# Two quantising passes of a gated MLP with linear attention: VectorE's long operations laid between its short ones, and TensorE's turns moved

**Trace summary.** How to read it: one execution, slowest core, us unless ns; L and a number is a source line. 1 busy time by engine, 2 the same in 40 slices (tenths; PEclk the granted TensorE clock), 3 DMA queues, 4 the chain that set the end, 5 groups by cost and what they waited for, 6 DMA issues and landing times.

```text
span 1970.8 us, 33673 instructions; the slowest of 8 cores (1960.8 to 1970.8 us)
## 1 busy us (share of the span) xinstructions
PE 1692.0 (86%) x9837; PEld 852.2 (43%) x10016; DVE 1532.3 (78%) x2712; ACT 791.3 (40%) x1202; POOL 643.5 (33%) x522
## 2 busy tenths in 40 slices
PE   1688888888893699899998999889999899998998
PEld 1333343433441344444444444444444444444444
DVE  7588898888972788787887778887787877887874
ACT  3355555555551233333333333333333333333332
POOL 6345455555542122232222222223222232222322
PEclk9899899999997799999999999999999999999999
DMA  9644444344327011121111211111111112111211
GB/s 206 154 117 144 135 140 133 122 150 149 101 80 199 28 47 49 44 71 53 44 49 44 68 56 44 49 44 60 60 49 48 45 59 64 45 49 44 69 45 38
DMA packets 147764, 157.51 MB, mean 80 GB/s; under 512 B 95617, under 2 KB 116097, under 8 KB 147330
## 3 DMA queue, kind: packets, MB, share of 16 engines
q1 hardware_dynamic: 140162, 146.95, 24.6%
q0 software_dynamic: 7424, 8.40, 2.9%
HBM read 124.40 MB, written 39.32 MB: 83 GB/s over the span
## 4 chain that ended last, share of the span: by engine, by line
DVE 27%; PE 24%; issue 11%; POOL 2%; SPq 2%; DMA 2%; ACT 1%; DVEq 1%; ACTq 0%; POOLq 0%
PE psG L1029 6%; PE psH L1035 6%; DVE bsc L858 6%; PE psD L1074 5%; PE psD L1119 4%; DVE hs L873 4%; DVE hs L852 3%; DVE bsc L861 3%; DVE brs L864 3%; DVE xf L873 2%; DVE hs L875 2%; SPq L769 2%; POOL xq L804 2%; DVE hs L866 1%; DVE xf L875 1%
## 5 line engine op out<-in xcount | busy, mean ns | idle before, releaser
L804 POOL TENSOR_TENSOR hq<-hs,bsc 128x512 bf16<-128x512 f32 x192 | 189.1, 985 | 782.0 <-DVE hs L875 767.1
L1029 PE MATMUL psG<-wgT,xqT 128*128 128x512 bf16 (+1 forms) x1472 | 333.3, 365 | 7.0 <-ACT hs L962 2.2
L1035 PE MATMUL psH<-wuT,xqT 128*128 128x512 bf16 (+1 forms) x1505 | 335.6, 362 | 1.6
L1074 PE MATMUL psD<-wdT,hqT 128*128 128x512 bf16 x1375 | 324.0, 380 | 1.8
L954 ACT ACTIVATE zz<-hs 128x512 bf16<-128x512 f32 x192 | 114.0, 594 | 386.8 <-DVE hs L866 386.7
L1035 PEld LDWEIGHTS psH<-wuT,xqT 128*128 128x128 bf16 x1536 | 151.0, 98 | 155.4 <-issue 1.9
L1029 PEld LDWEIGHTS psG<-wgT,xqT 128*128 128x128 bf16 x1536 | 150.2, 100 | 156.4 <-issue 14.2
L852 DVE TENSOR_TENSOR hs<-hs,psH 128x512 f32<-128x512 f32 x192 | 123.2, 642 | 109.5 <-PE psH L1035 78.8
L309 POOL TENSOR_TENSOR ws<-ws,brs 128x1024 f32<-128x1024 f32 (+1 forms) x68 | 131.2, 1930 | 180.4 <-DVE ws L403 173.0
L1074 PEld LDWEIGHTS psD<-wdT,hqT 128*128 128x128 bf16 x1408 | 131.4, 98 | 129.5 <-issue 1.3
L1119 PE MATMUL psD<-wP,xam 128*128 128x512 bf16 x512 | 154.6, 457 | 25.8 <-ACT xam L982 25.8
(11 more groups left out here) (92 smaller groups left out, 2569.3 us busy)
## 6 DMA issues: line engine op xcount, KB each, us to landing
x_sb<-x SPq DMA_DIRECT2D x32, 512.0 KB, 4.0
xf<-x SPq DMA_DIRECT2D x32, 512.0 KB, 4.4
xres<-x SPq DMA_DIRECT2D x32, 512.0 KB, 3.5
out<-xres SPq DMA_DIRECT2D x64, 256.0 KB, 2.0
ws<-wg SPq DMA_DIRECT2D x22, 512.0 KB, 3.7
ws<-wu SPq DMA_DIRECT2D x22, 512.0 KB, 3.8
ws<-wd SPq DMA_DIRECT2D x16, 512.0 KB, 4.5
xnT_d<-xnT SPq DMA_DIRECT2D x8, 1024.0 KB, 6.7
```

The costliest lines, as they stand in the source:

```text
L804: e.tensor_tensor(dst.rearrange("p (b k) -> p b k", k=16), source(n).rearrange("p (b k) -> p b k", k=16), bsc2[:, n % 4, 0:nb].unsqueeze(2 ...
L1029: mm = e.matmul(psG[m % 2][:, 0:w], xqT[:, j % 2, kc, :], wgT[:, kc, s0:s0 + w], start=(kc == 0), stop=(kc == KC - 1))
L1035: mm = e.matmul(psH[m % 2][:, 0:w], xqT[:, j % 2, kc, :], wuT[:, kc, s0:s0 + w], start=(kc == 0), stop=(kc == KC - 1))
L1074: mm = e.matmul(psD[:, 512 * h:512 * h + 512], hqT[:, m % 4, c, :], wdT[:, gk, 512 * h:512 * h + 512], start=(gk == 0), stop=(gk == DC - 1))
```

**Old kernel.**

| What | us |
|---|---|
| median of 3 runs | 1980.08 (1974.97 to 2081.51) |
| profiled execution | 1972.53, span of its slowest core 1970.8 |
| TensorE, VectorE busy, of the span | 1692.0, 1532.3 |
| ScalarE, GpSimd busy, of the span | 791.3, 643.5 |
| first K product; last Q product of pass 1 | 49.9; 596.1 |
| first turn of pass 2 | 618.0 |
| VectorE waits for x tile 4 at the start of the slots | 18.22, until 67.44 |
| TensorE waits for wP before the bias sum of pass 2 | 7.31, until 640.59 |
| spacing of the 32 tiles of pass 2 (ACT L989, 705.7 to 1960.5) | 1254.8 / 31 = 40.5 |
| 8 products of the projection (PE L1119), and the ones row behind them | 1.89 and 0.38 |

**Task.**

```python
def fp4_quant_dequant(x):              # blocks of 16 along the last dim
    scale = maximum(max(abs(xb)) / 6.0, 1e-12)
    return _GRID[searchsorted(_MID, abs(xb / scale))] * sign(xb) * scale
def fp4_linear(x, w):
    return fp4_quant_dequant(x) @ fp4_quant_dequant(w).T

xn = layernorm(x)                      # x (16, 2048, 1024) float32
# linear attention, 16 heads of 64
q = elu(xn @ Wq.T) + 1; k = elu(xn @ Wk.T) + 1; v = xn @ Wv.T
attn = (q @ (k^T v)) / maximum(q . sum(k), 1e-6)
s = (attn + conv3(xn, conv_w, conv_b)) @ Wp.T + bp
h = silu(fp4_linear(xn, w_gate)) * fp4_linear(xn, w_up)   # 2816 wide
out = x + s * silu(fp4_linear(h, w_down))
```

**Modification.** Pass 1: one weight task instead of four ahead of the slots, so 67 of 68 stand in the slots. VectorE takes the block maxima of task w+3 at the end of a slot and makes the scale and reciprocal at the start of the next. The shift of x's statistics stands between the two grid passes, and the block maxima between the two steps of the moments. GpSimd makes the product two tasks ahead, behind the output of the current one. An x tile is turned and evacuated three slots after its moments were begun, not two.

Pass 2: on VectorE the first grid pass of the job before stands between the block maxima and the scale of this job, and the second grid pass behind this job's product; a round of the attention's division is split in the same way. ScalarE takes the absolute values of the x jobs a segment later. TensorE runs both halves of the projection ahead of the turn of x, and the bias sum stands at segment 4 of tile 0 instead of segment 2. Two buffers swap places for the bias row's low part, and semaphores replace a counter.

```diff
-        LEAD = max(4, NW - (NSLOT - 4))
+        LEAD = max(1, NW - (NSLOT - 4))
...
-                turns.append(("x", tile_of(s - 2)))
+            if tile_of(s - 3) is not None:
+                turns.append(("x", tile_of(s - 3)))
             if task_of(s - 1) is not None:
...
                         deviation(n)
                     if n < LEAD:
                         product(n)
-                        if n:
-                            output(n - 1)
+                    if 0 < n <= LEAD:
+                        output(n - 1)
                 product(LEAD)
-                output(LEAD - 1)
+                if LEAD >= GT:
+                    output(LEAD - 1)
+                product(LEAD + 1)
                 for s in range(NSLOT):
                     g, sp = divmod(s, 12)
                     w = task_of(s)
                     if w is not None:
-
-                        e.wait_ge(wback, w + 1)
-                        if w + 1 < NW:
-                            product(w + 1)
                         output(w)
+                        if w + 2 < NW:
+                            product(w + 2)
                     if tile_of(s) is not None:
                         deviation(tile_of(s))
...
-                def front(w):
+                def scales(w):
                     sw = tasks[w][3]
                     nb = sw // 16
-                    e.wait_ge(w_in[w % 4], 16 * (w // 4 + 1))
-                    s_.up(e.tensor_reduce(bsc[:, w % 4, 0:nb],
-                                          ws[:, w % 4, 0:sw].rearrange("p (b k) -> p b k", k=16),
-                                          AX.X, ALU.max, apply_absolute_value=True))
-                    e.wait_ge(s_.sem, s_.n)
-                    s_.up(e.tensor_scalar(bsc[:, w % 4, 0:nb], bsc[:, w % 4, 0:nb], 1.0 / 6.0, 1e-12,
-                                          ALU.mult, ALU.max))
-                    e.wait_ge(s_.sem, s_.n)
+                    e.wait_ge(wmost, w + 1)
+                    e.tensor_scalar(bsc[:, w % 4, 0:nb], bsc[:, w % 4, 0:nb], 1.0 / 6.0, 1e-12,
+                                    ALU.mult, ALU.max).then_inc(wscaled, 1)
+                    e.wait_ge(wscaled, w + 1)
+                    if w >= 2:
+                        e.wait_ge(wy, w - 1)
                     e.reciprocal(brs[:, w % 2, 0:nb], bsc[:, w % 4, 0:nb]).then_inc(wfront, 1)
 
-                def back(w):
+                def maxima(w, i):
+
+
+                    if i is not None:
+                        part(i)
+                    if w is not None:
+                        sw = tasks[w][3]
+                        nb = sw // 16
+                        e.wait_ge(w_in[w % 4], 16 * (w // 4 + 1))
+                        e.tensor_reduce(bsc[:, w % 4, 0:nb],
+                                        ws[:, w % 4, 0:sw].rearrange("p (b k) -> p b k", k=16),
+                                        AX.X, ALU.max, apply_absolute_value=True).then_inc(wmost, 1)
+                    if i is not None:
+                        gather(i)
+                        variance(i)
+
...
+                def grid_up(w):
                     sw = tasks[w][3]
                     y, z = ws[:, w % 4, 0:sw], wz[:, 0:sw]
                     e.wait_ge(wabs, w + 1)
-                    s_.up(e.scalar_tensor_tensor(y, z, FLOOR, y, ALU.max, ALU.add))
-                    e.wait_ge(s_.sem, s_.n)
+                    e.scalar_tensor_tensor(y, z, FLOOR, y, ALU.max, ALU.add).then_inc(wraised, 1)
+
+                def grid_down(w):
+                    sw = tasks[w][3]
+                    y, z = ws[:, w % 4, 0:sw], wz[:, 0:sw]
+                    e.wait_ge(wraised, w + 1)
                     e.scalar_tensor_tensor(y, z, FLOOR, y, ALU.max, ALU.subtract,
                                            reverse1=True).then_inc(wback, 1)
...
                 for n in range(max(LEAD, GT)):
-                    if n < GT:
-                        moments(n)
-                    if n < LEAD:
-                        front(n)
+                    front(n if n < LEAD else None, n if n < GT else None)
+                    if 0 < n <= LEAD:
+                        grid_up(n - 1)
                     if n < GT:
                         shift(n)
-                    if 0 < n < LEAD + 1:
-                        back(n - 1)
+                    if 0 < n <= LEAD:
+                        grid_down(n - 1)
                 front(LEAD)
-                back(LEAD - 1)
+                if LEAD >= GT:
+                    grid_up(LEAD - 1)
                 front(LEAD + 1)
+                if LEAD >= GT:
+                    grid_down(LEAD - 1)
+                front(LEAD + 2)
                 for s in range(NSLOT):
-                    g, sp = divmod(s, 12)
-                    w = task_of(s)
+                    w, i = task_of(s), tile_of(s)
+                    if task_of(s - 1) is not None and task_of(s - 1) + 3 < NW:
+                        scales(task_of(s - 1) + 3)
                     if w is not None:
-                        back(w)
+                        grid_up(w)
                     if tile_of(s - 1) is not None:
                         shift(tile_of(s - 1))
+                    if w is not None:
+                        grid_down(w)
                     if s:
-                        leave(s - 1)
-                    if w is not None and w + 2 < NW:
-                        front(w + 2)
-                    if tile_of(s) is not None:
-                        moments(tile_of(s))
-                leave(NSLOT - 1)
+                        leave(s - 1, 0)
+                        leave(s - 1, 1)
+                    maxima(w + 3 if w is not None and w + 3 < NW else None, i)
+                leave(NSLOT - 1, 0)
+                leave(NSLOT - 1, 1)
...
-                evac_w(LEAD - 1)
+                if LEAD >= GT:
+                    evac_w(LEAD - 1)
                 for s in range(NSLOT):
                     g, sp = divmod(s, 12)
                     if s:
                         leave(s - 1)
-                    if tile_of(s - 2) is not None:
-                        evac_x(tile_of(s - 2))
+                    if tile_of(s - 3) is not None:
+                        evac_x(tile_of(s - 3))
...
+            def step(n, b=None, rest=None):
+
+
                 w = width(n)
...
-                s_.up(e.tensor_reduce(bsc2[:, n % 4, 0:nb], blk3, AX.X, ALU.max,
-                                      apply_absolute_value=True))
-                e.wait_ge(s_.sem, s_.n)
-                s_.up(e.tensor_scalar(bsc2[:, n % 4, 0:nb], bsc2[:, n % 4, 0:nb], 1.0 / 6.0, 1e-12,
-                                      ALU.mult, ALU.max))
-                e.wait_ge(s_.sem, s_.n)
-                s_.up(e.reciprocal(brs2[:, n % 2, 0:nb], bsc2[:, n % 4, 0:nb]))
-                e.wait_ge(s_.sem, s_.n)
+                e.tensor_reduce(bsc2[:, n % 4, 0:nb], blk3, AX.X, ALU.max,
+                                apply_absolute_value=True).then_inc(most, 1)
+                if b is not None:
+                    grid_up(b)
+                e.wait_ge(most, n + 1)
+                e.tensor_scalar(bsc2[:, n % 4, 0:nb], bsc2[:, n % 4, 0:nb], 1.0 / 6.0, 1e-12,
+                                ALU.mult, ALU.max).then_inc(scaled, 1)
+                if rest is not None:
+                    attend_max(*rest)
+                e.wait_ge(scaled, n + 1)
+                e.reciprocal(brs2[:, n % 2, 0:nb], bsc2[:, n % 4, 0:nb]).then_inc(recip, 1)
+                e.wait_ge(recip, n + 1)
                 e.tensor_tensor(blk3, blk3, brs2[:, n % 2, 0:nb].unsqueeze(2).broadcast_to([P, nb, 16]),
                                 ALU.mult).then_inc(prod, 1)
-
-            def back(n):
-                w = width(n)
-                y, z = source(n), zz[:, n % 2, 0:w]
-                e.wait_ge(absd, n + 1)
-                s_.up(e.scalar_tensor_tensor(y, z, FLOOR, y, ALU.max, ALU.add))
-                e.wait_ge(s_.sem, s_.n)
-                e.scalar_tensor_tensor(y, z, FLOOR, y, ALU.max, ALU.subtract,
-                                       reverse1=True).then_inc(grid, 1)
-
-            def attend(j, r):
-                p0, m = AR[r]
-                e.wait_ge(at_mm, 3 * j + r + 1)
-                s_.up(e.tensor_scalar(rden[:, p0:p0 + m, :], pair(0, m)[:, :, 128:130], 1e-6, None, ALU.max))
-                e.wait_ge(s_.sem, s_.n)
-                s_.up(e.reciprocal(rden[:, p0:p0 + m, :], rden[:, p0:p0 + m, :]))
-                e.wait_ge(s_.sem, s_.n)
-                if r == 0 and j:
-                    e.wait_ge(mix, 2 * j)
-                elif r == 0:
-                    e.wait_ge(bp_in, 32)
-                e.tensor_tensor(att[:, p0 * P:(p0 + m) * P].rearrange("p (a h q) -> p a h q", h=2, q=HD),
-                                pair(0, m)[:, :, 0:128].rearrange("p a (h q) -> p a h q", q=HD),
-                                rden[:, p0:p0 + m, :].unsqueeze(3).broadcast_to([P, m, 2, HD]),
-                                ALU.mult).then_inc(at_up, 1)
```

(155 more changed lines are left out.)

3 lines of the change are left out of this document (1 added, 2 removed).

**Forecast.** TensorE was taken to bind the second pass, which sets most of the time, and VectorE the first. Savings of 56 + 20 + 7 = 83 us took 1980 to about 1897, stated as 1900 us, range 1862 to 1945.

**Effect.** The kernel now needs 6.0% less time.

The changed kernel takes 1859.6 us (median of 4 runs, 1854.24 to 1934.35). In the slowest of the four, one half of the chip's cores had a lower granted clock, and such runs are left out of every ratio. Against the runs of the kernel before on the same chip the ratio is 0.9395, 95% interval 0.9347 to 0.9442. That is 6% faster; the forecast was 1900 us, and the measured time lies 2.4 us under the lower end of its range.

The account below looks back on a forecast made before the run.

Parts of the forecast that it names:

- In the second pass TensorE binds: Pass 2, 32 tiles, sets most of the time; TensorE binds there, busy 276 of 300 us against VectorE's 236.
- the 56 us: Pass 2: the projection's second half ahead of the turn of x removes most of TensorE's 68.7 us wait for xq.
- The xam wait stays: Pass 2: TensorE's 24.9 us wait for xam before the projection was expected to remain.
- VectorE can follow: Pass 2: independent work fills VectorE's idle gaps, 12.4 and 9.5 us in 600 us, about 1.5 us per 40.5 us tile.
- The danger named: Pass 2: VectorE waits 1 us for absolute values on half of each tile's eight jobs; 128 us lost, time 2025 us.
- 35 us won in the slots: Pass 1: turning x a slot later removes most of TensorE's wait for normalised x, 30.7 us in 430 us.
- 15 us lost to three more weight tasks: Pass 1: three more weight tasks in the slots cost about 5 us of VectorE each, leaving 20 us net.
- the start: Start of pass 1: bound by loads, so three fewer weight tasks there give little.
- 7 us were forecast for the bias sum: Between the passes: the bias sum moves behind more gate work and the 7.3 us wait for wP goes.
- The small scale of pass 1: Pass 1: took 1093 ns; a slot later it still meets GpSimd's two operations, so no gain was counted.

Follow-up runs that it names:

- four lead tasks: The whole change with four weight tasks ahead of the slots again and 64 in them; ratio to the kernel before 0.9368 (0.9351 to 0.9384).

**Why the prediction was right in its sign and missed its mechanism.**

What made the kernel faster is mostly pass 2, 79.2 of 113.5 us, and there it was two things. First, the projection's products came back to the full clock. Second, TensorE's standing fell from 93.3 to 55.1 us over the 31 tile steps, and that took two of the three new orders together: VectorE's (its long grid passes between its short operations) and ScalarE's (the absolute values of x a segment later). TensorE's own new order (both halves of the projection ahead of the turn of x), on which the forecast was built, added nothing to them. Over the 31 tile steps of each kernel:

| Kernel | us a tile | TensorE's waits, us | projection's 496 products, us |
|---|---|---|---|
| before | 40.5 | 93.3 | 150.8 |
| VectorE's order alone | 39.5 | 93.2 | 117.9 |
| TensorE's order alone | 39.6 | 92.4 | 121.8 |
| ScalarE's order alone | 40.6 | 91.5 | 151.4 |
| ScalarE's and TensorE's | 39.4 | 90.6 | 117.2 |
| whole change without ScalarE's | 39.6 | 98.1 | 120.1 |
| whole change without TensorE's | 37.7 | 44.0 | 120.0 |
| whole change | 37.9 | 55.1 | 117.2 |
| whole change, four lead tasks | 37.7 | 50.0 | 117.2 |

The last column falls by about 30 us as soon as VectorE's or TensorE's order is changed, and it falls only once; the two orders that gain 1.0 and 0.85 us a tile alone gain 0.9 together. The waits stay at 91 to 98 us until VectorE's and ScalarE's orders are both there. Of the 79.2 us, 38.2 are waits of TensorE, 33.6 the projection's products and 2.3 the ones rows behind them. This is a count of TensorE's time. It does not show what held the waits near 92 us in five kernels, nor whether VectorE's order alone gained by the clock or by VectorE's own time. No run had VectorE's and ScalarE's orders and nothing else.

How the two orders work together is read from the waits. Before, ScalarE took the absolute values of a job of the next x ahead of the next gate, and stood 230.2 us for VectorE to bring them, with the gate, the evacuation of the turned hq and that of xam behind it. VectorE needed its operations and their gaps, some 37 us of a 40.5 us tile (40.5 less 3.2 us of waits for other engines; an estimate). So each of the two engines stood for the other. With VectorE's order alone, it waited 157.0 us for gates where it had waited 11.4 us, and ScalarE still stood 191.7 us for x. With ScalarE's order alone the kernel took 0.999 of the time before. With all of the change but TensorE's order it took 0.937 of it. With all but ScalarE's order it took 0.9705, and VectorE waited for gates 120 times, 162.6 us; in the whole change it is 60 times:

```profile
DVE hs L947 <- ACT hs L1034: 113.6, 60, 4.6
```

Point by point:

- "In the second pass TensorE binds" was the step that failed, with the 56 us that the forecast drew from it. TensorE was the busiest engine, 276 of 300 us, but what it waited for only moved when it alone was reordered. With both halves of the projection ahead of the turn of x and nothing else changed, its wait for xq fell from 68.7 to 9.0 us and 43.2 us of waits for att came up. Its waits in all stayed the same over the 31 steps (93.3 to 92.4 us), and the gain was 0.85 us a tile (26 us in 31 steps), about what the projection's products took less. With that order taken out of the whole change, the time did not get worse: 0.937 (0.935 to 0.939), against 0.9395 (0.935 to 0.944) for the whole and 0.937 for the whole with four lead tasks, which ran on the same chip. The 56 us had the size of a wait that did vanish, but not its worth.
- "The xam wait stays" failed. It went from 24.9 to 0.9 us, because ScalarE no longer stood for x ahead of the evacuation. With ScalarE's old order in the changed kernel it is 29.8 us. The forecast named ScalarE's move only as a danger and gave it no term in the sum; it is what ended this wait.
- "VectorE can follow", with about 1.5 us a tile of gaps filled, had the mechanism and counted it as no gain. The gaps ahead of the scale and the second grid pass did go to 0. With VectorE's order missing the tile is 1.5 us longer.
- The slow products were not in the forecast: the projection's 512 products took 154.6 us before and 120.9 us after, 33.7 us of TensorE's time.
- The danger named, that the first grid pass would wait for absolute values that queue on ScalarE, did not come about. VectorE waits 0.2 us in all for ScalarE's absolute values in pass 2. Its waits are for the gate, 113.6 us.
- Pass 1 was forecast at 35 us won in the slots and 15 us lost to three more weight tasks in them, 20 net, with nothing for the start; it gave 26.1 us. With four lead tasks kept and the new order inside the slots, the 96 slots took 513.8 us (49.86 to 563.62) against 546.6 us (49.9 to 596.5), so 33 us are won there. With one lead task they took 530.9 us, and 525.9 and 528.1 us in the kernels without ScalarE's and without TensorE's order, so the three tasks cost 12 to 17 us, near the forecast. The term that was mis-sized is the start: the forecast said that three fewer tasks there give little, and the first K product came 10.7 us earlier. The 35 us were right in size by some luck. TensorE's wait for the normalised x did go (30.7 us to none, 130 to 560 us), but 36.8 us of waits for VectorE's K and Q results stand there, where 3.3 us stood before. Which of the moves inside the slots gave the 33 us was not tried apart.
- Between the passes 7 us were forecast for the bias sum, and the stretch from the first turn to the first evacuation became 8.2 us shorter. The agreement is luck. The 7.31 us for wP went, but at the same place TensorE now stands 13.20 us for a silu, and the gate product behind it starts 27.5 us after the first turn of pass 2 where it started 28.7 us after it. The stretch was 87.7 us before and is 79.5 us; with the bias sum moved and ScalarE's order old it is 85.6 us, and with ScalarE's order alone, the bias sum in its old place, 82.8 us. So most of the 8.2 us seems to be ScalarE's order. No run had the bias sum's move alone.

Sum of what was measured: 26.1 + 8.2 + 79.2 = 113.5 us, against 20 + 7 + 56 = 83. The miss is in pass 2. The 79.2 us there are over twice what any single order gave, which is why a sum of terms, each read from one engine's waits, could not find it: alone the three orders are worth 1.0, 0.85 and -0.1 us a tile, together 2.6.

What stays open is what sets the 37.9 us now. Nearly all of TensorE's standing, under 2 us a tile, lies before att or before xq, by its order, and the tile is 37.7 us either way on one chip.

**What to carry to other kernels.**

Where two engines hand work to each other in fixed orders, look on the faster one for an early operation that waits long for the slower one (here 230.2 us on ScalarE), and ask what stands behind it in its program; its price may show only after the slower engine is relieved. A busy share of 92% does not make an engine the limit: a wait that vanishes counts only if no other wait of the same engine grows by as much. Add up all waits of the busiest engine, and the time of its products apart from them, for each kernel: two changes that both bring back the clock do it only once. Try the parts alone and also taken out of the whole, for a part that is worth nothing alone can be worth 3% in company.

**What the runs showed of the hardware.**

Behind some stands of 2 to 3 us TensorE's products ran below the full clock, and behind others of that length they did not. Before, at two tiles:

```profile
1203.17 1.89 PE L1119 MATMUL psD<-wP,xam 128*128 128x512 bf16 x8
...
1239.99 3.42 PE L1119 MATMUL psD<-wP,xam 128*128 128x512 bf16 x8 [1.02 <-ACT xam L982]
```

In 1238 to 1244 us the mean granted clock is 0.72, between its two levels of 2.4 and 1.2 GHz; in 1197 to 1203 us it is 1.00. Ahead of the slow eight, TensorE had stood 1.20 us for hqT, turned four blocks (0.38 us) and stood 1.02 us for xam; ahead of the fast eight it had stood 2.04 us for xq. With ScalarE's order alone the stand is one of 2.98 us for xq, and the eight products behind the turn took 2.96 us:

```profile
1202.59 0.61 PE L1056 MATMUL psT<-ident,xq 128*128 128x128 bf16 x8 [2.98 <-POOL xq L804]
1203.03 2.96 PE L1119 MATMUL psD<-wP,xam 128*128 128x512 bf16 x8
```

In the whole change a tile has a stand of about 1.9 us for att, and the clock is 1.00. So a change of where TensorE stands can be worth time though it stands as long: with VectorE's order alone its waits over the 31 steps were the same (93.3 and 93.2 us), and the projection's products took 32.9 us less. The traces do not tell which stands bring the lower clock. The Trainium skill, "TensorE: Matmul & The Clock Gate", section "What's actually happening", describes a gate that passes only some of the clock pulses, half of them when the array has been idle. By that rule, these traces agree, at 3.42 against 1.89 us for the same eight products.

VectorE's first grid pass, which has two inputs in SBUF, takes longer when it begins while GpSimd is at work. It took 639 ns on average in its old place and 794 ns in the new one, 155 ns more on 192 of them, 30 us of VectorE's time that the interleaving gave back. In 1000 to 1300 us of the changed kernel the 24 that began during an operation of GpSimd took 984 ns in the mean, and none of the 23 others over 0.68 us. One that took 1.29 us in the changed kernel, with GpSimd's output of x beside it:

```profile
1205.04 1.06 POOL L866 TENSOR_TENSOR xq<-xf,bsc 128x512 bf16<-128x512 f32 x1 [2.94 <-DVE xf L914]
...
1205.35 1.29 DVE L908 SCALAR_TENSOR_TENSOR hs<-zz,hs 128x512 f32<-128x512 bf16 x1
```

It ends 0.54 us after GpSimd's, where one alone takes 0.68 us. The Trainium skill, "SBUF — State Buffer", section "Who interferes with whom", says that a VectorE instruction with two SBUF inputs contends with a GpSimd instruction that reads SBUF, calls the shared ports an exclusive lock, and has the order of issue decide who blocks. By that rule, this trace agrees: the pass that came second ended late. The small scale of pass 1, which the forecast expected to gain nothing from its move since it still meets GpSimd's operations, took 1057 ns before and 992 ns after (100 to 540 us).
